# A graph layer on one core: the first counts are issued ahead of the wait for edge rows, and the first step's words are loaded in the prologue

## The diff under test

TensorE issues the five counts of the first sub-block before it waits for the first edge rows, instead of one ahead of each of its five edge products. VectorE builds the one-hots of the first five counts before those of the first four sub-blocks. The words of the first step (destination base and offsets) are loaded into VectorE's registers in the prologue, after the work that stands behind chunk 5, instead of ahead of the steps. ScalarE clears all three pieces of the first step's counts ahead of its first copy; later steps are cleared as before.

```diff
@@ ScalarE, copies of counts
                     for c in range(TILES[i]):
-                        if c in CLEAR_AT:
+                        if i == 0 and c == 0:
+                            for piece in range(len(CLEAR_AT)):
+                                clear(0, piece)
+                        if i > 0 and c in CLEAR_AT:
                             clear(i, CLEAR_AT.index(c))
                         copy_counts(i, c, words)
@@ VectorE, prologue (WORDS_AT = 5; bases and words_of are moved up unchanged)
+            def words_of(i):
+                subs = (*bases(packed[0:1, i, 0:1], N - 1, ...),
+                        *bases(packed[0:1, i, 1:3], 2 ** 24 - 1, ...))
+                return subs, bases(packed[0:1, i, 3:3 + (TILES[i] + 1) // 3], 2 ** 24 - 1, ...)
...
                 for f in between.get(c, ()):
                     f()
+                if c == WORDS_AT:
+                    first_words = words_of(0)
             third_part(NCH - 2)
@@ VectorE, ahead of the steps
+                for k in range(CHOTS):
+                    count_hot(k)
                 for n in range(HOTS_AHEAD):
                     sub_hot(n)
-                for k in range(CHOTS):
-                    count_hot(k)
-                words_next, step_base = words_of(0), {}
+                words_next, step_base = first_words, {}
@@ TensorE, steps
                         n = i * SPS + p
+                        if n == 0:
+                            for c in range(COUNTS[0][J]):
+                                count(c)
                         open_sub(n)
                         for j in range(J):
                             at = p * J + j
                             for c in range(COUNTS[i][at], COUNTS[i][at + 1]):
-                                count(TILE0[i] + c)
+                                if n > 0:
+                                    count(TILE0[i] + c)
```

More of the change, by code:

```diff
@@ L93 @@
 EARLY_NODES = 80
+WORDS_AT = 5
 TURNED_AT = 4
@@ L694, in third_part, with bases @@
                 dve.tensor_copy(parts[:, slice(*CHUNKS[c]), 2, :], rest(c)).then_inc(parts_ready, 1)
+            def bases(ap, top, why):
+                return nc.values_load_multi_w_load_instructions(
+                    ap, engines=[dve.engine], min_val=0, max_val=top, skip_runtime_bounds_check_because=why)[1]
+            def words_of(i):
+                subs = (*bases(packed[0:1, i, 0:1], N - 1, "it is an edge's dst, which names a node"),
+                        *bases(packed[0:1, i, 1:3], 2 ** 24 - 1, "each is made of three numbers below 256"))
+                return subs, bases(packed[0:1, i, 3:3 + (TILES[i] + 1) // 3], 2 ** 24 - 1,
+                                   "each is made of three numbers below 256")
             between = {0: (low,), 1: (floats,), 2: (high, falls_in_rows), 3: (far_rows,), 4: (far_steps,), 5: (far_tail,)}
@@ L775, in count_hot @@
                                       ).then_inc(chot_ready, 1)
-                def bases(ap, top, why):
-                    return nc.values_load_multi_w_load_instructions(
-                        ap, engines=[dve.engine], min_val=0, max_val=top, skip_runtime_bounds_check_because=why)[1]
                 def add_sub(n, base):
```

## The program it belongs to

```python
h = jnp.maximum(_layernorm(x), 0.0)
agg_src  = segment_sum(h[src], dst, num_segments=6250)
agg_edge = segment_sum(edge_attr_128, dst, num_segments=6250)
out = x + relu(concatenate([h, agg_src, agg_edge], axis=1) @ W.T + b)
```

## The kernel as it stood

| what | before |
|---|---|
| median of 3 runs | 668.75 us (667.38 to 671.23) |
| the profiled execution's own time | 668.84 us |
| its span in the trace | 667.0 us |
| TensorE busy (matmul / weight load) | 90% / 82% |
| GpSimd, VectorE, ScalarE busy | 69%, 58%, 48% |
| granted clock of TensorE, 54 to 90 us | 0.50 |
| granted clock of TensorE, 96 to 330 us | 1.00 |
| chain that ended last, by engine | PE 56%, POOL 14%, DVE 9%, issue 8%, ACT 5%, DMA 4% |

### Its profile

One profiled execution on the slowest core, in us unless ns is written; L12 is line 12 of the kernel. 1 busy time (PEld: TensorE's weight loads), 2 busy tenths in 40 slices (PEclk: granted clock), 3 DMA queues, 4 the chain that ended last, 5 costly groups with the idle time before them and its releaser, 6 DMA issues.

```text
span 667.0 us, 22761 instructions
## 1 busy us (share of the span) xinstructions
PE 600.3 (90%) x7936; PEld 549.3 (82%) x7936; DVE 385.0 (58%) x1473; ACT 319.7 (48%) x497; POOL 462.4 (69%) x473
## 2 busy tenths in 40 slices
PE   0763799999999999999999879999899899999996
PEld 0332699898999989989989779899899899898986
DVE  5875526656665566556556554664654655746622
ACT  5984324445444554454444533553554444435430
POOL 7204777777777777777777777777777777777730
PEclk9886569999999999999999999999999999999999
DMA  9347577677675666666756655565675566655611
GB/s 243 72 155 224 146 203 213 195 207 228 156 198 161 173 192 164 170 183 173 199 157 170 189 162 144 168 194 151 166 192 155 158 195 169 182 159 167 184 39 36
DMA packets 83775, 113.28 MB, mean 170 GB/s; under 512 B 23607, under 2 KB 56223, under 8 KB 83659
## 3 DMA queue, kind: packets, MB, share of 16 engines
q1 hardware_dynamic: 61285, 65.85, 33.6%
q0 software_dynamic: 21904, 44.88, 26.2%
q10 hardware_dynamic: 470, 1.06, 0.6%
HBM read 103.75 MB, written 8.00 MB: 168 GB/s over the span
## 4 chain that ended last, share of the span: by engine, by line
PE 56%; POOL 14%; DVE 9%; issue 8%; ACT 5%; DMA 4%; DVEq 3%; ACTq 0%; SPq 0%; POOLq 0%
PE apply_ps L1034 19%; PE win_ps L1001 17%; POOL gathered L471 14%; PE count_ps L1019 10%; PE win_ps L1007 4%; ACT counts L567 3%; DMA gathered<-h_table,gather_idx 2%; DVE counts L807 2%; PE turn_ps L945 2%; DVEq L807 1%; PE turn_ps L947 1%; PE turn_ps L946 1%; DMA h<-x 1%; DVE parts L694 1%; DVE stats L606 1%
## 5 line engine op out<-in xcount | busy, mean ns | idle before, releaser
L471 POOL DMA_INDIRECT gathered<-h_table,gather_idx x455 | 442.4, 972 | 162.5 <-issue 160.4
L567 ACT CAST counts<-count_ps 128x600 f32 (+1 forms) x325 | 231.1, 711 | 319.6 <-PE count_ps L1019 316.5
L1034 PE MATMUL apply_ps<-counts,parts 128*128 128x137 bf16 (+1 forms) x3822 | 287.0, 215 | 0.2 <-DVE acc L792 0.2
L1034 PEld LDWEIGHTS apply_ps<-counts,parts 128*128 128x128 bf16 x3822 | 244.2, 101 | 20.7 <-issue 0.3
L1001 PE MATMUL win_ps<-hot,edge_rows 128*128 128x64 f32 x1560 | 254.6, 280 | 0.9 <-DVE acc L792 0.9
L1001 PEld LDWEIGHTS win_ps<-hot,edge_rows 128*128 128x128 f32 x1560 | 220.0, 198 | 4.4 <-issue 1.0
L807 DVE TENSOR_TENSOR counts<-counts,count_ps 128x50 f32 x299 | 112.5, 376 | 184.6 <-ACT counts L567 171.8
L1019 PE MATMUL count_ps<-hot_code,hot_lo 128*128 128x325 bf16 x650 | 148.5, 311 | 27.7 <-DVE counts L807 16.8
L774 DVE TENSOR_SCALAR hot_code<-iota_h,code_t 128x650 bf16<-128x650 f16 x325 | 131.1, 403 | 0.2
L773 DVE TENSOR_SCALAR hot_lo<-iota_h,lo_t 128x128 bf16<-128x128 f16 x325 | 87.6, 270 | 3.4 <-PE count_ps L1019 3.3
L1019 PEld LDWEIGHTS count_ps<-hot_code,hot_lo 128*128 128x128 bf16 x650 | 58.4, 114 | 34.3 <-issue 32.9
(11 more groups left out here) (115 smaller groups left out, 214.1 us busy)
## 6 DMA issues: line engine op xcount, KB each, us to landing
edge_rows<-edge_attr SPq DMA_DIRECT2D x156, 320.0 KB
gathered<-h_table,gather_idx POOLq DMA_INDIRECT x455
h_table<-parts SPq DMA_DIRECT2D x5, 768.0 KB
h<-x SPq DMA_DIRECT2D x4, 768.0 KB, 6.1
out<-h SPq DMA_DIRECT2D x12, 256.0 KB
h<-x SPq DMA_DIRECT2D x5, 512.0 KB, 10.2
h_table<-parts SPq DMA_DIRECT2D x1, 576.0 KB
edge_rows<-dst ACTq DMA_DIRECT2D x1, 390.0 KB
```

The lines of the kernel that those rows point to most:

```text
L471: pool.indirect_dma_start(gathered[:, slot, j, :], None, h_dram, bass.IndirectOffsetOnAxis(ap=gather_idx[:, g, j:j + 1], axis=0)).then_inc ...
L567: act.copy(o.rearrange("p (a q) w -> p a q w", a=2), count_ps[:, 2 * (k % 2):2 * (k % 2) + 2, 0:HALF].rearrange("p a (q w) -> p a q w", w= ...
L1034: last = pe.matmul(apply_ps[:, 0:n], parts[:, m // PARTS, m % PARTS, :], counts[:, i % 2, m // PARTS, 0:n], start=m == 0, stop=m == NT * P ...
```

## On the chip

Change in run time: +0.39%.

The changed kernel takes 672.29 us (median of 20 runs, 669.17 to 676.09) against 669.49 us before (20 runs, 667.38 to 672.99). The ratio is 1.0039, with a 95% interval of 1.0025 to 1.0052: it became slower, by 2.6 us (1.7 to 3.5 us, the ratio and its interval times 669.49).

The account below looks back on a forecast made before the run. The prediction took the back-to-back gather stream, started by the stored table, to bound the kernel up to about 393 us. 3.3 us off, about 3 back, up to 0.3 for loads, and a little gain: near -0.7, 668.0 us, range 665.0 to 670.5.

Parts of the forecast that it names:

- The step that failed: First-step word loads moved into the prologue: they fall where VectorE idles 1.43 us and may cost up to 0.3 us.
- up to 0.3 us: Prologue: what the moved loads of words may cost the table's store, and so the gathers.
- 3.3 us off, 3 back: TensorE leaves the first stage some 3.3 us earlier; longer waits for gathers give about 3 us back.
- the -0.7 us: Whole kernel: forecast sum of the change in time, near -0.7 us.
- fewer collisions and jitter: Whole kernel: source of the little gain said to be left, with no size of its own.
- the gather stream sets the time: Up to TensorE's last gather wait, around 393 us: 455 back-to-back gathers set the time, their start hanging on the stored table.
- a later table: Prologue: a later stored table, one of two ways to a slower kernel, near 671 us; slower by over 0.5%: chance 0.12.
- The lead of the counts: Start of first step: first count about 4.2 us ahead, once its one-hot is made right behind the tail's (about 54.8 us).
- The second half of the step: First sub-block: sixth count from 66.25 to near 63 us, as products (estimated 2.6 us) no longer fill gaps between counts.
- a lead is absorbed: Gather waits up to around 393 us: being 3.3 us ahead only lengthens them, giving about 3 us back.

## Review

### Why the prediction was wrong

**The main cause.** The three loads of words that the change puts into the prologue hold VectorE for 3.36 us (1.16, 1.01 and 1.19 us in the chain of waits). They stand ahead of the conversion of a chunk's third part, where VectorE idles 3.60 us and no longer 1.43, so they put it off by 2.2 us; with it the table in HBM is complete later, and with the table the first gather. With the loads put back behind the one-hots and all else as changed, the first gather came at 58.61 us instead of 60.77, 2.16 us earlier, and the kernel took 669.4 us, a ratio to before of 0.9986 (0.9963 to 1.0009) instead of 1.0039 (1.0025 to 1.0052). The measured loss is 2.6 us (1.7 to 3.5). Against the trace of before the first gather is 2.8 us later; 0.7 us of that was there ahead of the loads and belongs to the profiled execution, as the kernel with the loads put back had it too. With six loads in the prologue of the kernel before, the ratio was 1.0075 (1.0046 to 1.0104), and the first gather 4.85 us later than that of a kernel run beside it without loads there: 3.69 us by the hold, 1.16 us by a lower clock of TensorE behind it. The three loads alone in the kernel before gave 1.0022 (0.9998 to 1.0046), which by itself would not have been enough; its first gather, at 60.83 us, was late by 2.0 us of hold and 0.9 us of the lower clock.

**The step that failed** was a term of the sum: the prediction let the loads fall into 1.43 us of idle time and cost "up to 0.3 us"; they cost 2.2 us. It had no row for them and reckoned with the idle time alone. The trace of the kernel before has the row (VectorE's sequencer, shortest, median and longest in ns, first and last start in us):

```profile
L779 DVEq TENSOR_LOAD <-packed x78: 308/529/1205, 55.0 to 616.5; - x78
```

The first load begins at 55.0 us, while the engine works off its nine one-hots (54.10 to 58.10 us), and a load can take 1.2 us. So they showed no gap of their own in VectorE's rows because they overlapped, not because they were short. The chain of the kernel with the loads put back shows the same, loads between one-hots that run on. In the prologue the instructions ahead of the loads are a chain of small ones, each waiting for the last, so the queue is empty when the loads come, and their length is seen in full: 3.36 us of loads in 3.60 us of idle time. By the Trainium skill ("Perfetto Trace Analysis", section "Sequencer Loop"), a sequencer pushes engine instructions into a queue and carries out control instructions itself; by that rule, loads behind a filled queue cost nothing and behind an empty one all they take, and these traces agree (loads from 55.0 us under one-hots; 3.60 us idle without them).

The sum had a second flaw: 3.3 us off, 3 back and up to 0.3 us for the loads come to nothing, and the -0.7 us rested on "fewer collisions and jitter" without a row.

**What held: the gather stream sets the time.** The prediction said that GpSimd's 455 gathers run back to back from the stored table on, and that only their start counts. With eight memsets ahead of the first gather and nothing else touched, that gather came 5.02 us behind the start of the memsets, the last gather began 5.4 us later than before, and the kernel took 4.5 us more (2.5 to 6.5). In the changed kernel the last wait of TensorE for a gather ends 3.0 us later than before (400.97 against 397.96 us). In all eight traces the last gather's start and the end of the span are 28.4 to 30.9 us apart. The prediction named a later table as the way to a slower kernel, near 671 us, and gave slower than 0.5% a chance of 0.12; the loss is 0.39%, so the time stayed within 0.5%, but on the other side and outside the range.

**The lead of the counts was mis-sized, too.** The first count was to come 4.2 us earlier, as soon as its one-hot is there. Against the first gather it moved by 2.23 us. With the loads and without them in the prologue it came 5.67 and 5.68 us behind the start of the last third part (53.93 to 59.60, 51.81 to 57.49), and 2.3 and 2.1 us after the end of its one-hot (hot_code begun at 56.89 and 54.97 us, 0.38 us long). With VectorE held back behind the branch it came 0.15 us after its one-hot (67.54 to 67.69). So it was not the one-hot that TensorE waited for; that it was still on its way through the branch fits the equal distances, but no row names it. The second half of the step read a wrong row: 66.25 us is the seventh count of the kernel before, the sixth is

```profile
65.20 0.70 PE L1019 MATMUL count_ps<-hot_code,hot_lo 128*128 128x325 bf16 x2 [0.43 <-DVE counts L807]
```

and it came at 66.60 us in the changed kernel. Against the first gather that is a lead of 1.4 us (5.83 us behind it instead of 7.23), where the prediction had 3.3 for the stage.

**That a lead is absorbed** is compatible with all runs and not settled. With the lead but no loads in the prologue the time moved by -0.9 us, between -2.5 and +0.6. A program that was in effect the kernel before, measured beside it, gave 0.9988 (0.9967 to 1.0010), the same shift. The 1.4 us that were left of the lead are inside the interval as well as nothing. Holding VectorE back by 9.8 us was meant to settle it from the other side; it made the counts 7.4 us later against the first gather and the kernel 5.8 us slower (3.9 to 7.8), but it also slowed one gather from 0.95 to 4.18 us, so the stream was late too and the run doesn't say which of the two it was.

### What to carry to other kernels

A register load that shows no gap behind a filled queue is hidden, not free. Its price can be read in the sequencer's own row even there (up to 1.2 us a load in the kernel before). Before it is moved, look at what the engine has in its queue at the new place, and at what waits behind it there. An engine's idle 1.4 us in a prologue is slack only if what is put into it is measured to fit; here the loads held the store on which a stream without slack hangs, and the 2.2 us of delay were in the time (2.6 us, 1.7 to 3.5). Where a stream of gathers fills its engine from first to last, begin with what starts it, and price an earlier start of other engines against that start.

### What the runs showed of the hardware

- A load of words from SBUF into VectorE's registers takes 1.00 to 1.19 us in the first three in the prologue. The next three, directly behind, took 0.31, 0.53 and 0.75 us. In the kernel before the median of its 78 loads is 0.53 us and the longest 1.2 us. Why the first three are the dear ones no run shows.
- The hold can cost more than its length, since TensorE idles with it. From the start of the held third part to the first gather it is 11.3 us in the kernels of before and after, 12.5 us with six loads and 12.2 us with the three loads alone. With six loads TensorE's granted clock was 0.50 between 52 and 56 us, its lower level of 1.2 GHz, after 4.58 us of idle time, and the next pair of matmuls took 1.62 us where it takes 0.88 in the kernel run beside it. In the changed kernel the clock stayed at 1.00 from 50 to 54 us, after 2.90 us of idle time; with the three loads alone it was 0.56 from 50 to 52 us, after 2.88 us. So the length of this idle time alone doesn't tell it. The timeline of the kernel with six loads and its windows (us, busy time and instructions of PE, PEld, DVE, ACT, POOL, granted clock, DMA share, GB/s):

```profile
53.02 1.62 PE L884 MATMUL count_ps<-h,ident 128*128 128x384 f32 x2 [4.58 <-DVE parts L694]
```
```profile
52.00:56.00 4.00, 2.98 (x8) 1.49 (x9) 1.24 (x2) 1.01 (x3) 0.00 (x0) 0.50 0.55 178
```

- A single gather took 4.18 us on GpSimd, where the median is 0.95 and no other run has one above 1.49: it was issued 0.4 us after VectorE had begun nine one-hots in a row and ended 0.12 us after the last of them (69.97 and 69.85 us). The longest gather of the changed kernel, 1.49 us, is its first, issued while VectorE ended the same row of one-hots. By the Trainium skill ("SBUF — State Buffer", the warning on VectorE blocking GpSimd's transfers), GpSimd writes the descriptors of its transfers itself and is locked out of the port pair that they share while VectorE runs an operation in a two-port performance mode. The 4.18 us agree with it in direction, but whether these one-hots ran in that mode no trace shows, and no run here isolates it.
